# Graph attention with LayerNorm on eight cores: GpSimd issues the transfers of adjacency chunks 2 to 7 one to two comparison steps earlier

**Trace summary.** The page is one execution under the profiler, slowest core; times in us unless marked ns, Lnnn a source line. Parts: engine busy times, 40 slices in busy tenths (PEclk is TensorE's granted clock), DMA queues, the critical chain, the costliest instruction groups (busy, mean ns, idle before and its releaser), DMA issues.

```text
span 255.7 us, 10386 instructions; the slowest of 8 cores (247.6 to 255.7 us)
## 1 busy us (share of the span) xinstructions
PE 195.6 (77%) x4558; PEld 185.9 (73%) x4558; DVE 220.1 (86%) x239; ACT 193.8 (76%) x337; POOL 205.0 (80%) x306
## 2 busy tenths in 40 slices
PE   5999594997877299912997598899578659998910
PEld 4699354997866299912997597899478659998910
DVE  1566598999999998985999779999999949999995
ACT  2399577999989579989599999999999967421000
POOL 2059949999999939999995999999999999960040
PEclk9988885788888668875688678689999968999985
DMA  6999999400059400494298009807913950001001
GB/s 126 295 311 159 79 85 80 46 3 3 3 44 82 46 1 5 41 85 45 19 77 73 8 3 88 81 3 67 92 17 31 82 59 4 5 3 46 4 3 41
DMA packets 4126, 14.96 MB, mean 59 GB/s; under 512 B 368, under 2 KB 1520, under 8 KB 3184
## 3 DMA queue, kind: packets, MB, share of 16 engines
q0 software_dynamic: 2064, 8.39, 39.5%
q1 hardware_dynamic: 2016, 5.90, 8.2%
HBM read 38.93 MB, written 0.52 MB: 154 GB/s over the span
## 4 chain that ended last, share of the span: by engine, by line
PE 34%; DVE 24%; issue 18%; DMA 16%; POOL 3%; ACT 2%; SPq 1%; DVEq 0%; POOLq 0%; ACTq 0%
PE psum L888 29%; DMA edge<-adj 12%; DVE kept L597 8%; DVE shared L606 5%; DMA shared<-xT 4%; PE psum L827 4%; DVE kept L592 3%; POOL kept L341 2%; DVE G L679 2%; DVE psum L672 2%; ACT kept L497 1%; PE psum L802 1%; SPq L295 1%; POOL F L355 1%; DVE stats L701 1%
## 5 line engine op out<-in xcount | busy, mean ns | idle before, releaser
L341 POOL TENSOR_SCALAR kept<-s_rows,d_steep 128x512 uint8<-128x512 f32 x226 | 152.3, 690 | 0.1
L474 ACT ACTIVATE kept<-s_rows,d_steep 128x512 uint8<-128x512 f32 x236 | 147.1, 720 | 3.4 <-PE psum L888 3.4
L888 PE MATMUL psum<-G,kept 128*128 128x66 f16 x2048 | 76.6, 202 | 13.9 <-issue 9.5
L888 PEld LDWEIGHTS psum<-G,kept 128*128 128x128 fp8e4 x2048 | 72.8, 103 | 15.0 <-issue 14.2
L888 PE MATMUL psum<-F,shared 128*128 128x66 f16 x2048 | 77.3, 203 | 5.9 <-issue 5.7
L888 PEld LDWEIGHTS psum<-F,shared 128*128 128x128 fp8e4 x2048 | 74.6, 104 | 6.3 <-issue 6.0
L597 DVE TENSOR_TENSOR kept<-psum,kept 128x2048 int32<-128x2048 int32 (+1 forms) x33 | 73.5, 2226 | 5.4 <-POOL kept L341 2.4
L606 DVE TENSOR_TENSOR shared<-kept,psum 128x2048 int32<-128x2048 int32 (+1 forms) x33 | 73.2, 2219 | 0.6
L827 PE MATMUL psum<-identb,edge 128*128 128x128 bf16 x256 | 23.1, 242 | 22.0 <-DMA edge<-adj 18.3
L827 PEld LDWEIGHTS psum<-identb,edge 128*128 128x128 bf16 x256 | 17.5, 109 | 23.2 <-DMA edge<-adj 15.9
L592 DVE SCALAR_TENSOR_TENSOR kept<-s_rows,d_steep,psum 128x512 uint8<-128x512 f32 x28 | 20.8, 744 | 8.8 <-PE psum L827 8.8
(11 more groups left out here) (98 smaller groups left out, 112.9 us busy)
## 6 DMA issues: line engine op xcount, KB each, us to landing
edge<-adj POOLq DMA_DIRECT2D x7, 1024.0 KB, 16.3
shared<-xT SPq DMA_DIRECT2D x8, 512.0 KB, 11.0
edge<-adj POOLq DMA_DIRECT2D x2, 512.0 KB, 18.7
own_xT_sb<-own_xT SPq DMA_DIRECT2D x2, 256.0 KB, 8.7
y<-own_x SPq DMA_DIRECT2D x1, 512.0 KB, 17.0
out<-y SPq DMA_DIRECT2D x2, 256.0 KB, 2.5
params_sb<-params SPq DMA_DIRECT2D x1, 129.0 KB, 2.5
```

The costliest lines, as they stand in the source:

```text
L341: last = nc.gpsimd.tensor_scalar(to, s, 1.0, dd, ALU.mult, ALU.add)
L474: last = nc.scalar.activation(to, s, ACT.Relu, bias=dd)
L888: last = nc.tensor.matmul(acc[n][:, col:col + BC], masks[:, h, u, b * P:(b + 1) * P, e], values[:, q * QB + u * E + e, h].rearrange("p s c ...
```

**Old kernel.**

- time, median of 2 runs: 258.04 us (256.43 to 259.66)
- profiled execution: its time, and its span on the slowest core (6): 257.5 us, 255.7 us
- spans of cores 0 to 7: 254.7, 247.6, 248.0, 249.6, 254.2, 248.4, 255.7, 250.3 us
- busy on core 6: VectorE, GpSimd, TensorE, ScalarE: 220.1, 205.0, 195.6, 193.8 us
- transfers of a chunk (1024 KB each), issue to landing: 16.3 us median, 14.1 to 33.7

**Computes.**

```
x: (8192, 128) f32      adj: (8192, 8192) of 0 and 1      4 heads of 32 columns
Wh    = (x @ W.T) per head                       # (4, 8192, 32)
e     = leaky_relu(Wh @ a1 + (Wh @ a2).T, 0.2)   # (4, 8192, 8192)
alpha = softmax(where(adj == 0, -inf, e), axis=-1)
out   = layernorm(x + concat_heads(alpha @ Wh))
```

**Modification.** Only the table of steps changes. The code that reads it, and the wait for the buffer, stay as they are.

```diff
-    LOAD_AT = {2: 6, 3: 10, 4: 13, 5: 17, 6: 21, 7: 25}
+    LOAD_AT = {2: 5, 3: 8, 4: 12, 5: 15, 6: 19, 7: 23}
```

**After the run.** Faster: a run takes 2.5% less time than it did.

The changed kernel took 250.57 us (median of 11 runs, 248.98 to 252.25) beside 256.88 us for the kernel before in the same rounds (10 runs, 255.43 to 262.64): a ratio of 0.975, 95% interval 0.9713 to 0.9786, 6.3 us faster.

What follows compares the result with a forecast made beforehand. VectorE was taken to bound the 32 steps. From 258 us the forecast took 9.5 (waits of 8.3 plus 2.4, less about 1 for returning waits), giving 248.5 us, 8 times in 10 between 244.5 and 253.0.

Steps and rivals of the forecast that it cites:

- both holds vanish: TensorE before chunks 2 and 3: earlier issue lands both before TensorE asks, removing its stops of 5.34 and 10.35 us.
- TensorE is late because of two transfers: TensorE in the 32 steps: chunks 2 and 3, landing 16.4 and 16.1 us after issue, make it late.
- the first hold is mostly absorbed: TensorE before chunk 2: the 5.34 us stop is mostly covered by the transpositions' two steps of lead.
- TensorE stays behind after the second hold, since its step is nearly as long as VectorE's,: After the 10.35 us stop before chunk 3: TensorE stays behind, and VectorE pays 8.3 plus 2.4 us in pieces.
- The sum: VectorE's waits on the path: 8.3 plus 2.4, at most 10.7 us, less about 1 us for returning waits: 9.5 us.
- The GpSimd term: VectorE's 2.4 us of waits for GpSimd's comparison, blamed on held buffers stopping GpSimd, counted as gained.
- The level: Time of the whole kernel before the change, from which the gain was taken: 258 us.
- The rival: Earlier issue of chunks 5 to 7: GpSimd waits for buffers, some 4 us three times; about 260 us, slower chance 0.04.
- GpSimd as the next limit: After the waits vanish in the 32 steps: GpSimd, nearly always busy, limits next; no size given.

**Why the prediction was right in direction and too high in size.**

**The main cause.** The kernel is 6.3 us faster (256.88 to 250.57 us) because no chunk of the adjacency now lands after TensorE asks for it. Before, TensorE stood on the slowest core for 5.34 us before chunk 2 and for 10.35 us before chunk 3, came behind, and VectorE, which sets the pace, waited for its transpositions. With the old table but transfers cut to a sixteenth, which land in 3.0 us, the kernel took 250.45 us, so the place of the issues earns nothing by itself. Such short transfers also rid TensorE of its gaps (idle stretches put down to issue), but with the new table these cost nothing that shows: 250.57 us with full transfers, 250.73 with short ones. What is left as the cause is the late chunks.

**That both holds vanish**, the stops of TensorE before chunks 2 and 3, was right: chunk 3 is issued at 88.08 us and asked for at 112.23, and after 60 us no core shows a hold.

**That TensorE is late because of two transfers** was the step that failed. Moving chunk 3 alone removed its hold and gained nothing that shows (255.57 beside 256.53 us): TensorE still stood 5.65 us before chunk 2 on the slowest core, and now 4.37 us before chunk 4. With chunks 2 to 4 moved, which takes both forecast holds away, a hold of 3.68 us stood before chunk 5; the four runs (252.07 to 259.12 us, median 256.32 beside 255.67) show no gain, though they lie too far apart to rule out a small one. With chunks 2 to 5 it was 252.90 beside 256.88 us. The trace of before showed no wait for the later chunks (0.16 us on one core aside) only because earlier holds had put TensorE behind them; moving chunks 4 to 7 alone is worth nothing (256.12 beside 256.53 us). The forecast of a gain survived because the change moved the whole row. By the forecast's own reasoning that was luck: it named chunks 5 to 7 only as a risk.

**That the first hold is mostly absorbed** held in part: left alone with chunks 3 and 4 moved, a hold of 6.07 us, with gaps of 2.60 and 2.00 us behind it, reached VectorE as 2.3 us (0.46 + 1.87) on the core that was read, so the two steps by which transpositions run ahead of their use took up more than half. Moving chunk 2 alone gave 254.86 beside 256.53 us. The times, 253.42 us beside 255.67 for the former (interval of the ratio 0.971 to 1.000), don't settle its price.

**That TensorE stays behind after the second hold, since its step is nearly as long as VectorE's,** was right in the outcome and incomplete in the reason. On the slowest core of before its undisturbed step took 4.9 us where VectorE's took 6.1 (near 95 us), and 4.3 to 4.8 where VectorE's took 5.3 (near 175 us), so it won time back in each step; but gaps of 16.7 us in all between 120 and 216 us took that away again. Of the 8.3 us that VectorE waited for transpositions, 2.9 stand right behind the hold and 5.4 behind such gaps. Gaps alone don't make these waits: with the holds gone, that core has none, though 11.4 us of gaps remain. Holds without gaps no run shows.

**The sum** was too high: 9.5 us forecast (8.3 + 2.4 us of waits less some 1 us), 6.3 measured. On the slowest cores of the two profiles, 8.3 us of waits for transpositions left 3.0, not 1, and the 2.4 us of waits for GpSimd, counted as a gain, rose to 3.3. A wait of 1.7 us for the sums of TensorE, not counted, fell away, and one of 1.0 us for ScalarE came. So 12.4 us of waits became 7.3, which is 5.1 us less, and the spans differ by 5.8 (255.7 and 249.9). The GpSimd term had the wrong sign, and its reason, that held buffers had stopped GpSimd, is not in the trace: from 60 to 216 us GpSimd waited on that core for ScalarE alone. VectorE's waits for it are 3.2 to 3.3 us with short transfers too, where TensorE holds nobody. That fits GpSimd's own pace, which a faster VectorE meets more often; no run tested it. The 3.0 us left on the slowest core come from TensorE's gaps, but as a rule they cost little, since without any gap the kernel takes 250.73 us. Nor is one core's wait the measure's gain: the time is that of the slowest of eight, and another core was the slowest afterwards. The level was off as well, by 1.2 us: the kernel before took 256.88 us in the rounds that count, 258.04 in the two known runs.

**The rival** of GpSimd standing 4 us three times before its buffers came to 2.4 us in two waits on the slowest core. **GpSimd as the next limit** fits: its share of the chain that ended last went from 3% to 34% between the slowest cores, and from 3% to 65% on core 6. That it is busy there for 49.86 of the 50 us from 166 to 216 us tells nothing, since before it was 49.85, and no run made GpSimd faster.

What stays open, beside the price of each hold alone, is why the slowest core still ends 2 to 6 us behind the fastest with short transfers, where in the profiled executions all cores show nearly the same waits.

**What to carry to other kernels.**

When a consumer waits for some of a stream of transfers, the trace can hide that later ones are late too: each hold gives the next transfer time to land. Ask of every later transfer whether it would still be in time if the consumer had not been held, by its issue, its time to landing and the consumer's undisturbed pace, and move the row together. And a wait on the engine that sets the pace is gained only down to the pace of the next engine: look whether that one's waits will grow rather than count them as saved.

**What the runs showed of the hardware.**

TensorE's gaps put down to issue come with the edge transfers. In three profiled executions (before, and the change twice) all 168 gaps after 60 us, on all cores, began 2 to 19 us after an edge transfer was issued and ended by 19.2 us, and all but 12 began before it had landed; they run to 4.3 us, and with transfers of a sixteenth the size there is none. They also stand before the same matmuls, whenever those run: here with 57 of a set of 64 to go, in the kernel before

```profile
143.45 2.64 PE L888 MATMUL psum<-G,kept 128*128 128x66 f16 x57 [2.64 <-issue]
```

and in the changed one

```profile
136.90 3.13 PE L888 MATMUL psum<-G,kept 128*128 128x66 f16 x57 [1.59 <-issue]
```

Counted along the matmuls and weight loads in TensorE's trace, the 168 gaps fall on only 18 places, and each place lies 255 to 257 instructions, or 768 or 1025 (some three and four times 256), behind the one before it. That fits instructions which arrive in blocks. The page of the changed kernel has a queue for instructions, packets and MB, with 16.4 KB to a packet (0.59 MB over 36):

```profile
q8 instruction: 36, 0.59, 1.0%
```

The 9173 instructions of TensorE on a core make 36 blocks of 256, as many as there are packets. The traces also hold the time of each packet: every one of the 168 gaps ends 1.1 to 1.7 us after such a packet has moved. So the gaps are waits for the next block. The packets themselves took 0.9 to 1.9 us, beside an edge transfer as without one, so a block that comes late has started late; what delays its start no run here shows.

The Trainium skill ("Runtime: NRT & Kernel Launch", section "Instruction fetch mechanics") says that an engine's instructions are refilled in blocks of 16 KiB by a DMA queue of the sequencer's own, and that the cost of crossing a block is mostly hidden. The packet size agrees, and so does the hiding with transfers of 64 KB, where there is no gap; with transfers of 1024 KB the gaps run to 4.3 us.

TensorE's granted clock mattered little here once nothing held it: in the profiled execution of the change with short transfers, core 0 at a mean granted clock of 0.952 of full speed spans 246.3 us and core 6 at 0.841 spans 246.4.
